# The second expert router: its last four groups routed one at a time, in the slot behind their logits

### What does this kernel compute?

```
x = x + attn_a(layernorm(x)); x = x + ffn(layernorm(x))
x = x + attn_b(layernorm(x)); x = x + ffn(layernorm(x))

def ffn(inputs):                                # the parts that reach the output
    tokens = layer_norm(residual, ln_gamma, ln_beta)
    logits = tokens @ gate_weight.T             # 8 experts
    probs = softmax(logits); top1 = argmax(logits)
    onehot = one_hot(top1, E)
    rank = sum((cumsum(onehot, axis=0) - onehot) * onehot, -1)
    keep = rank < CAPACITY                      # 256
    weight = probs[top1] * keep
    slot = where(keep, rank, 0)
    dispatch = zeros((E, CAPACITY, H)).at[top1, slot].add(tokens * keep)
    h = gelu(einsum('ech,ehi->eci', dispatch, wi))
    expert_out = einsum('eci,eih->ech', h, wo)
    return residual + weight * expert_out[top1, slot]
```

### What does the change do?

The second router has six batches instead of four: groups 0 and 1, groups 2 and 3, and then 4, 5, 6 and 7 alone. Their logits are made in slots 9, 11, 12, 13, 14 and 15, and each batch is placed one slot later. For the last three batches `choose` also goes to the slot behind the logits, as does the exponential on ScalarE (for the others that goes to the beginning of the next slot's work). The puts of slot 13 are those of groups 3 and 4, and slot 16 has those of group 7 alone. The counts of the late batches get a PSUM bank of their own. From slot 10 on, VectorE computes the shift for the router's normalisation (`dve_shift("e1")`) one slot earlier, behind the sums; in slots 10 to 12 ScalarE's normalisation for the channel mix (`act_apply("n4")`) goes between the second and the third relu.

```diff
-LOGITS, PLACE = TOKENS + 1, TOKENS + 2
+ROUTED = ([(2 * q, 2) for q in range(QUARTERS)], [(0, 2), (2, 2), (4, 1), (5, 1), (6, 1), (7, 1)])
+LOGITS = [first + n - 1 + TOKENS for first, n in ROUTED[1]]
+LATE = 3
+PUTS = {10: (0,), 11: (1,), 12: (2,), 13: (3, 4), 14: (5,), 15: (6,), 16: (7,)}
...
+        def router_bank(f, q, bank):
+            tiles = TG * ROUTED[f][q][1]
+            return bank[:, 0:tiles * EXPERTS].rearrange("p (t e) -> p t e", e=EXPERTS)
...
-            return PS[:, 1 if f == 1 else 4 + q % 2, 0:TQ * EXPERTS].rearrange("p (t e) -> p t e", e=EXPERTS)
+            return router_bank(f, q, PS[:, (1 if q < 2 else 0) if f == 1 else 4 + q % 2, :])
...
+        def batch(f, b):
+            first, n = ROUTED[f][b]
+            return slice(TG * first, TG * (first + n))
+
+        def of_batch(f, b, ap):
+            return ap[:, 0:TG * ROUTED[f][b][1]]
...
             # pe_logits
-                    pe.wait_ge(sem("e1_index"), q)
-            for g in (2 * q, 2 * q + 1):
+                    pe.wait_ge(sem("e1_index"), min(q, 2))
+                    pe.wait_ge(sem("e1_sub"), q)
+            first, n = ROUTED[f][q]
+            for g in range(first, first + n):
...
             # pe_counts
                 pe.wait_ge(sem("e1_sub"), q + 1)
+                if q >= 2:
+                    pe.wait_ge(sem("t4_out"), GROUPS)
+                    pe.wait_ge(sem("e1_index"), q)
...
             # GpSimd
-                        if i >= PLACE and (i - PLACE) // 2 < QUARTERS:
-                            first = TG * (i - PLACE)
-                            pool_put(pool, 1, range(first, first + TG if i + 1 < SLOTS_B else TILES))
+                        for g in PUTS.get(i, ()):
+                            pool_put(pool, 1, range(TG * g, TG * g + TG))
...
             # ScalarE
+                if i - 1 in LOGITS[:LATE]:
+                    act_probs(act, 1, LOGITS.index(i - 1))
                 if i >= TAIL:
                     if in_slot(i, TOKENS):
                         act_apply(act, "e1", x, i - TOKENS, 1)
-                    if in_slot(i, APPLY4):
-                        act_apply(act, "n4", r, i - APPLY4, 0)
                 if in_slot(i, HIDDEN):
...
                     for j in range(FT):
+                        if j == 2 and i >= TAIL and in_slot(i, APPLY4):
+                            act_apply(act, "n4", r, i - APPLY4, 0)
                         act.wait_ge(sem("b_fk"), FT * g + j + 1)
...
-                if i >= LOGITS and (i - LOGITS) % 2 == 0:
-                    act_probs(act, 1, (i - LOGITS) // 2)
+                if i - 1 in LOGITS[LATE:]:
+                    act_probs(act, 1, LOGITS.index(i - 1))
...
             # TensorE
-                if i >= PLACE and (i - PLACE) % 2 == 0:
-                    pe_counts(pe, 1, (i - PLACE) // 2)
+                if i == LOGITS[-1]:
+                    pe_logits(pe, 1, len(LOGITS) - 1)
+                if i - 1 in LOGITS:
+                    pe_counts(pe, 1, LOGITS.index(i - 1))
                 if in_slot(i, HIDDEN):
                     value(i)
-                if i >= LOGITS and (i - LOGITS) % 2 == 0:
-                    pe_logits(pe, 1, (i - LOGITS) // 2)
+                if i in LOGITS[:-1]:
+                    pe_logits(pe, 1, LOGITS.index(i))
...
             # VectorE
-                if in_slot(i, TOKENS):
+                if in_slot(i, TOKENS) and i <= TAIL:
                     dve_shift(dve, "e1", i - TOKENS, 1)
...
-                if i >= LOGITS and (i - LOGITS) % 2 == 0:
-                    choose((i - LOGITS) // 2)
-                if i >= PLACE and (i - PLACE) % 2 == 0:
-                    place((i - PLACE) // 2)
+                if in_slot(i, ADD) and i >= TAIL:
+                    dve_shift(dve, "e1", i - ADD, 1)
+                if i - 1 in LOGITS[LATE:]:
+                    choose(LOGITS.index(i - 1))
+                if i - 1 in LOGITS:
+                    place(LOGITS.index(i - 1))
+                if i in LOGITS[:LATE]:
+                    choose(LOGITS.index(i))
```

More of the change, by code:

```diff
@@ L280, in turn_bank @@
             return PS[:, g % 2, :]
+        def router_bank(f, q, bank):
+            tiles = TG * ROUTED[f][q][1]
+            return bank[:, 0:tiles * EXPERTS].rearrange("p (t e) -> p t e", e=EXPERTS)
         def logit_bank(f, q):
             if (f, q) == (0, 0):
-                return task_bank(task_number("log", 0, 0))[:, 0:TQ * EXPERTS].rearrange("p (t e) -> p t e", e=EXPERTS)
-            return PS[:, 1 if f == 1 else 2 + q % 2, 0:TQ * EXPERTS].rearrange("p (t e) -> p t e", e=EXPERTS)
+                return router_bank(f, q, task_bank(task_number("log", 0, 0)))
+            return router_bank(f, q, PS[:, 1 if f == 1 else 2 + q % 2, :])
         def count_bank(f, q):
             if (f, q) == (0, 0):
-                return task_bank(task_number("cnt", 0, 0))[:, 0:TQ * EXPERTS].rearrange("p (t e) -> p t e", e=EXPERTS)
-            return PS[:, 1 if f == 1 else 4 + q % 2, 0:TQ * EXPERTS].rearrange("p (t e) -> p t e", e=EXPERTS)
+                return router_bank(f, q, task_bank(task_number("cnt", 0, 0)))
+            return router_bank(f, q, PS[:, (1 if q < 2 else 0) if f == 1 else 4 + q % 2, :])
         def tiles_in(g):
             return slice(TG * g, TG * g + TG)
+        def batch(f, b):
[3 more added lines that the diff above has]
+            return ap[:, 0:TG * ROUTED[f][b][1]]
         def seqs_in(g):
@@ L334, in act_probs @@
                 act.wait_ge(sem(f"e{f}_den"), q - 1)
-            nc.scalar.activation(rt[f][2 + q % 2], rt[f][q % 2], ACT.Exp).then_inc(sem(f"e{f}_prob"), 1)
+            nc.scalar.activation(of_batch(f, q, rt[f][2 + q % 2]), of_batch(f, q, rt[f][q % 2]), ACT.Exp).then_inc(sem(f"e{f}_prob"), 1)
         def act_norm(act, name, src, q, which, part, parts=1):
@@ L401, in pe_logits @@
                 if q >= 1:
-                    pe.wait_ge(sem("e1_index"), q)
-            for g in (2 * q, 2 * q + 1):
+                    pe.wait_ge(sem("e1_index"), min(q, 2))
+                    pe.wait_ge(sem("e1_sub"), q)
+            first, n = ROUTED[f][q]
+            for g in range(first, first + n):
                 pe.wait_ge(sem(f"e{f}_tokT"), g + 1 if f else g - 1)
                 for i in range(TG):
-                    last = nc.tensor.matmul(logit_bank(f, q)[:, TG * (g % 2) + i, :],
+                    last = nc.tensor.matmul(logit_bank(f, q)[:, TG * (g - first) + i, :],
                                             tokT[f][:, g % 2, P * i:P * i + P], gateT[:], start=True, stop=True)
@@ L422, in counts_of @@
             earlier = count_bank(f, q)
[L423 to L426, removed]
+            tiles = batch(f, q)
+            mm(earlier, tri[:, 0, :], onehot[:, tiles, :], start=True, stop=False)
+            for j in range(tiles.stop - 1):
+                to = slice(max(j + 1, tiles.start), tiles.stop)
+                last = mm(earlier[:, to.start - tiles.start:, :], tri[:, 1, :],
                           onehot[:, j:j + 1, :].broadcast_to([P, to.stop - to.start, EXPERTS]), start=False,
-                          stop=(j == TQ * q + TQ - 2))
+                          stop=(j == tiles.stop - 2))
             return last
@@ L460, in pe_experts @@
             pe.wait_ge(sem("wi_in"), 16)
-            pe.wait_ge(sem(f"e{f}_index"), QUARTERS)
+            pe.wait_ge(sem(f"e{f}_index"), len(ROUTED[f]))
             for e in range(EXPERTS):
@@ L475, in pool_put @@
             for j in tiles:
-                pool.wait_ge(sem(f"e{f}_index"), j // TQ + 1)
+                pool.wait_ge(sem(f"e{f}_index"), sum(TG * first <= j for first, _ in ROUTED[f]))
                 nc.gpsimd.indirect_dma_start(
@@ L535, in dve_router, with pri, per_expert, cut @@
             rtf, rsf = rt[f], rs[f]
-            mx, rank, keep, t1, t2, t3, t4, t5 = rsf[2:10]
+            scratch = rsf[2:10]
             token = route[:, EXPERTS:EXPERTS + TILES]
             own = route[:, EXPERTS + TILES:EXPERTS + 2 * TILES]
-            pri = route[:, 0:EXPERTS].rearrange("p (t e) -> p t e", t=1).broadcast_to([P, TQ, EXPERTS])
-            def per_expert(v):
-                return v.rearrange("p (t e) -> p t e", e=1).broadcast_to([P, TQ, EXPERTS])
-            def choose(q):
-                qs = tiles_of(q)
-                sub, first = rtf[q % 2], rsf[q % 2]
+            def pri(f, q):
+                tiles = TG * ROUTED[f][q][1]
+                return route[:, 0:EXPERTS].rearrange("p (t e) -> p t e", t=1).broadcast_to([P, tiles, EXPERTS])
+            def per_expert(f, q, v):
+                tiles = TG * ROUTED[f][q][1]
+                return v.rearrange("p (t e) -> p t e", e=1).broadcast_to([P, tiles, EXPERTS])
+            def choose(q):
+                def cut(ap):
+                    return of_batch(f, q, ap)
+                mx = cut(scratch[0])
+                qs = batch(f, q)
+                sub, first = cut(rtf[q % 2]), cut(rsf[q % 2])
                 if (f, q) == (0, 0):
@@ L550, in choose @@
```

(23 more changed lines are left out.)

### What does the profiler show before the change?

One profiled execution on the slowest core, in us unless ns is written; L12 is line 12 of the kernel. 1 busy time (PEld: TensorE's weight loads), 2 busy tenths in 40 slices (PEclk: granted clock), 3 DMA queues, 4 the chain that ended last, 5 costly groups with the idle time before them and its releaser, 6 DMA issues.

```text
span 1223.5 us, 17250 instructions
## 1 busy us (share of the span) xinstructions
PE 961.5 (79%) x5996; PEld 731.4 (60%) x5996; DVE 1020.8 (83%) x1317; ACT 915.2 (75%) x1672; POOL 950.8 (78%) x541
## 2 busy tenths in 40 slices
PE   5699999999999999999999977674373577888281
PEld 2266776766766766767767767564272245676281
DVE  7699999999999999999999999987244999864241
ACT  2699999999999999999999998855132467555130
POOL 4399999999999999999999998876754344355553
PEclk9799999999999999999999997785586789988586
DMA  6324334334243323223233234304113000000115
GB/s 184 115 69 133 110 99 133 96 111 138 88 122 96 87 92 97 84 95 95 84 100 90 83 99 129 93 21 183 49 57 87 0 1 1 1 12 25 36 55 152
DMA packets 80726, 104.01 MB, mean 85 GB/s; under 512 B 7321, under 2 KB 45081, under 8 KB 80257
## 3 DMA queue, kind: packets, MB, share of 16 engines
q1 hardware_dynamic: 77568, 96.55, 26.7%
q0 software_dynamic: 3072, 6.36, 1.5%
HBM read 85.49 MB, written 17.40 MB: 84 GB/s over the span
## 4 chain that ended last, share of the span: by engine, by line
DVE 35%; issue 24%; PE 20%; POOL 11%; ACT 7%; DMA 2%; POOLq 0%; DVEq 0%; SPq 0%; ACTq 0%
DVE r L1491 16%; DVE PS L1485 6%; POOL wi L1122 3%; PE PS L752 3%; POOL dispatched L477 3%; PE PS L731 3%; PE PS L467 2%; PE PS L456 2%; ACT work L949 2%; ACT wo L933 2%; PE PS L788 2%; ACT rows_out L659 2%; DVE stats L631 1%; PE PS L1346 1%; DVE work L1600 1%
## 5 line engine op out<-in xcount | busy, mean ns | idle before, releaser
L1122 POOL TENSOR_TENSOR wi<-r,work 128x1024 f32<-128x1024 f32 x256 | 601.9, 2367 | 59.1 <-DVE r L1491 56.5
L1491 DVE TENSOR_TENSOR_SCAN r<-wo,PS 128x1024 f32<-128x1024 f32 x256 | 573.4, 2275 | 6.0 <-PE PS L731 1.6
L752 PEld LDWEIGHTS PS<-ident,wi 128*128 128x128 f32 x2048 | 237.5, 143 | 85.4 <-issue 66.6
L752 PE MATMUL PS<-ident,wi 128*128 128x128 f32 x2048 | 273.5, 278 | 6.2 <-POOL wi L1122 5.1
L949 ACT ACTIVATE work<-work,bT 128x256 f32<-128x256 f32 x528 | 223.8, 496 | 0.9 <-PE PS L731 0.7
L731 PE MATMUL PS<-ident,work 128*128 128x128 f32 x1056 | 146.9, 284 | 44.2 <-DVE r L1491 43.2
L933 ACT ACTIVATE wo<-work,acols 128x510 f32<-128x510 f32 x256 | 169.1, 711 | 4.2 <-DVE r L1491 3.8
L933 ACT ACTIVATE wo<-x,acols 128x510 f32<-128x510 f32 x256 | 167.5, 710 | 4.6 <-DVE x L1464 3.1
L731 PEld LDWEIGHTS PS<-ident,work 128*128 128x128 f32 x1056 | 120.9, 145 | 62.4 <-DVE r L1491 60.9
L788 PE MATMUL PS<-xT,w_misc 128*128 128x512 f32 x256 | 125.9, 609 | 1.9 <-ACT xT L702 1.7
L477 POOL DMA_INDIRECT dispatched<-rows_out,put_at x64 | 63.4, 990 | 36.4 <-DVE rows_out L585 19.5
(11 more groups left out here) (196 smaller groups left out, 1723.7 us busy)
## 6 DMA issues: line engine op xcount, KB each, us to landing
work<-c_rows SPq DMA_DIRECT2D x256, 256.0 KB, 3.2
combined<-slots SPq DMA_DIRECT2D x4, 1024.0 KB, 6.0
r<-combined SPq DMA_DIRECT2D x8, 512.0 KB, 6.0
dispatched<-slots SPq DMA_DIRECT2D x2, 1040.0 KB, 7.2
work<-dispatched SPq DMA_DIRECT2D x8, 260.0 KB, 3.7
x<-x_in SPq DMA_DIRECT2D x4, 512.0 KB, 7.4
x_beta<-wi SPq DMA_DIRECT2D x4, 512.0 KB, 2.9
x<-x_beta SPq DMA_DIRECT2D x4, 512.0 KB, 5.2
```

Source lines behind the costliest of these rows:

```text
L752: last = nc.tensor.matmul(y4[:, i, h, :], hC[:, s % RING, UT * h + P * i:UT * h + P * i + P], ident[:], start=(n == 0 and i % 2 == 0 and h ...
L1122: nc.gpsimd.tensor_tensor(halves_of(hC[:, s % RING]), halves_of(hs[:, s % RING]), Cs[:, s % C_RING, :].rearrange("p (h t) -> p h t", h=1). ...
L1491: nc.vector.tensor_tensor_scan(hs[:, s % RING, way], dA[:, s % RING, way], flat(X[s % 2])[:, way], 0.0, ALU.mult, ALU.add).then_inc(sem("m ...
```

### How long did it take before?

| | us |
|---|---|
| median of 3 runs (lowest to highest) | 1223.32 (1220.76 to 1223.34) |
| profiled execution | 1225.55 |
| its span in the trace | 1223.5 |
| busy: VectorE (DVE) | 1020.8 (83%) |
| busy: TensorE (PE) | 961.5 (79%) |
| busy: GpSimd (POOL) | 950.8 (78%) |
| busy: ScalarE (ACT) | 915.2 (75%) |

### What was expected?

No engine is full; the end waits for the last dispatched rows, behind a slot-by-slot chain through ScalarE, TensorE, VectorE and GpSimd. Gains 6 + 3 + 5 - 4 = 10 us give 1213 us, range 1206 to 1220.

### What happened to the run time?

The kernel needs nearly the same time, 0.47% less.

The changed kernel takes 1218.24 us (median of 8 runs, 1216.63 to 1222.37), the kernel before 1224.55 us (8 runs beside them, 1220.76 to 1229.09). The ratio is 0.9953, with a 95% interval of 0.9936 to 0.9969: faster by 5.8 us by the ratio, between 3.8 and 7.8 (the medians differ by 6.3).

What follows compares the result with a forecast made beforehand.

Steps and rivals of the forecast that it cites:

- "little" and 2.5 us of gain: Slots 10 and 11: little gain in slot 10, where VectorE is busy throughout; some 2.5 us in slot 11.
- forecast 4 us: Slot 12: second hidden matmuls wait behind two relus, not the second normalisation, and the router's shift comes earlier; some 4 us more.
- 3 + 5 - 4 = 4 us: From slot 13 on: 3 us gained in slot 13, 5.0 from fewer final puts, less 4 for extra rounds.
- two extra rounds: Choose, counts and place, some 5.5 us a round: six instead of four, the last after group 6's placement; plus 4 us.
- forecast 5.0: At the end: four of the eight puts behind the last index go, 1.26 us apart; minus 5.0 us.
- The picture of four puts at the end: At the end: of eight puts behind the last index four go, minus 5.0 us.
- part of the 3 us: Slot 13: exponential moves behind next gate and normalisation, last group's shift ahead of a placement; about 4 us, 3 kept.

### Why the prediction had the direction right and the size wrong

The prediction was 1213 us, 10 us less than before; measured were 1218.24, 5.8 us less by the ratio (3.8 to 7.8). The measured time is inside the range that was given, 1206 to 1220.

The pieces below are read from one trace of each kernel: slots 10 and 11 from VectorE's maximum over the router's first logits to the sum that closes group 5 in slot 12; slot 12 from there to group 6's sum in slot 13; the end from there to the last put. An index is the last step of a placement, for which the puts wait.

The main cause of the gain: the eight puts that end the router began 7.9 us sooner, counted from its first logits (77.49 against 85.40 us). Of that, 5.1 us came behind slot 13's sum, most of it from the six batches: with the batches alone this piece was 3.8 us shorter, with the new order and the early shift but four batches only 0.9; the early shift added 1.3 to what the batches gave. Before, groups 6 and 7 were one batch, and the logits, choose and counts of both stood behind group 7's tokens. After, group 6's logits are made ahead of those tokens' transposes, and its choose is done before group 7's logits begin: from the transposes of group 7's tokens to the first of the eight puts it is 7.17 us instead of 9.91 (7.02 with the batches alone). The other 2.9 us came in slot 12, from the normalisation between the relus: with the old order back, and the rest changed, that slot's piece was 16.53 us again, 16.52 before and 13.64 after. By time, the six batches alone made the kernel 0.22% faster, the new order and the early shift alone 0.23%, all together 0.47%.

- **Slots 10 and 11, forecast as "little" and 2.5 us of gain: wrong, and the step that failed.** They gained nothing (37.09 us before, 37.15 after). The prediction took GpSimd's square behind four puts as staying where it was, and counted nothing for what TensorE does behind its wait for it. But in slot 10 the earlier relus let a square run beside VectorE's multiply-add, which took 2.73 us instead of 1.28; behind it came the first placement, its four puts, and the square of slot 11, 1.05 us later than before. TensorE, which the change had made ready sooner, then idled 2.34 us for that square. Its next matmuls, on the values, still began 1.50 us sooner than before (25.88 us behind the first logits, 27.38 before), but they ran at a granted clock of 0.50, and the first tile's took 2.94 us instead of 1.55, so nothing of it was left. The two losses, 1.05 and 1.39 us, are about the 2.5 that was forecast. With the first eight puts (four of them ahead of that square) one slot later the kernel took 1212.64 us and this piece 33.02 us; with the old order in slot 10 alone, 1215.55 us and 34.43. So by the traces 4.1 us, more than the forecast had counted on in these two slots, were held back by where the puts stand.
- **Slot 12, forecast 4 us: measured 2.88.** The new order alone gave 2.9 and the early shift 0.7 (14.36 us with the shift back), but the batches took 0.7 (17.23 us with the batches alone): group 4's logits and choose now stand ahead of slot 13's sum. Order and shift with four batches gained 3.6 (12.92 us), so the forecast was near for what it counted and left out what the batches cost here. TensorE waited 1.06 us instead of 3.30 for the second pair of hidden matmuls, and the pair took 1.98 us instead of 3.78, at a granted clock of 1.00 instead of 0.50. What the exponential of the previous batch costs, still ahead of the router's normalisation, no run shows. (The forecast's 2.5 and 4 make 6.5, of which its sum took 6.)
- **The end, forecast 3 + 5 - 4 = 4 us: measured 5.1.** From slot 13's sum to the transposes of group 7's tokens it was 2.35 us less (19.53 instead of 21.88; forecast 3), from there to the last index 1.55 more (11.01 instead of 9.46; forecast 4 for two extra rounds of choose, counts and place), and from the last index to the last put 4.30 less (4.99 instead of 9.29; forecast 5.0). So the extra rounds were priced far too high, and that made up in part for the gain that slots 10 and 11 didn't have: luck, not foresight. The picture of four puts at the end was wrong too. Eight stand in a row as before (8.83 us; 8.84 before), only behind group 6's index, and the sixth round is hidden behind group 6's puts: group 7's index is ready 1.03 us before its first put.
- **The early shift, part of the 3 us.** It earned 1.3 us at the end and 0.7 in slot 12's piece, and cost 1.5 in slots 10 and 11, through TensorE's idle time and clock: with the shift back the kernel took 1219.50 us and the stretch from the first logits to the last put 86.87 us against 86.32. It had that cost only beside the new order on ScalarE; with the old order slots 10 and 11 took 36.74 us with it and 36.85 without.
- **What stays open.** The traces show 7.9 us up to the last put, the times 5.8. The stage before, with the same code, was reached up to 6.1 us apart in the eight profiled executions, so one profile of each kernel can't say where the 2 us lie; the pieces behind it repeat better (slot 12's is 13.64 and twice 13.65 us in three kernels that share its code). The order on ScalarE, 2.5 us by the traces up to the last put and 1.45 to the end, isn't seen in the times at all (1217.57 us without, 1218.24 with). And group 6's index could come sooner: TensorE makes group 7's logits (1142.99) ahead of group 6's counts (1144.69), which VectorE had ready to go at 1142.57. No run has the other order; it could bring 1.03 us at most, an estimate: group 7's index was ready only that long before its first put.

### What carries over to other kernels?

Before counting a wait that goes away, look what the freed engine waits for next: here GpSimd's order of puts and squares took the gain away again, and moving the first eight puts by one slot was worth 4.2 us up to the last put, where ScalarE's new order was worth 2.5. Where a serial issue of transfers ends a stage, count how many are left behind which index: here the smaller batches paid by starting the row of eight sooner, not by shortening it. An engine that is made ready early only to idle can come back slower, as TensorE did behind its 2.34 us.

### What did the hardware show that was not expected?

VectorE's multiply-add over 128x1024 with two inputs in SBUF took 2.73 us where GpSimd's square over SBUF data ran beside it (1074.92 to 1077.65 us, the square 1074.67 to 1076.57), and 1.28 us with the old order in slot 10, where the square began after it. The Trainium skill, "SBUF — State Buffer", section "Who interferes with whom", says that VectorE and GpSimd share a pair of ports as an exclusive lock. The traces agree: the added 1.45 us is nearly the 1.65 us that the square still had to run.

TensorE's granted clock was 0.97 while it idled 2.2 us, 0.50 in the 3 us of matmuls that followed, and 1.00 over the same matmuls where, with the old order in slot 10, the gap before them was 0.34 us. The two levels are 1.2 and 2.4 GHz. The Trainium skill, "TensorE: Matmul & The Clock Gate", Part 1, says that the chip sets this clock by how busy TensorE has been; the traces agree, with 2.94 against 1.55 us for the same matmuls. So the changed kernel and the one with the shift back, whose value matmuls began at the same point (25.9 us behind the first logits), were 1.5 us apart at slot 12's sum. In the kernel with the new order and the early shift but four batches, TensorE idled 2.35 us at this place too, and the same matmuls took 2.46 us (1090.83 to 1093.29).
